# Moving the row-maximum transfers of an attention and recurrent-gate kernel from the SyncE queue to the ScalarE queue

## The chip, the cores and the metric

The kernel runs on one core of one Trainium2 chip. The metric is the device time of one execution in microseconds (us). Three runs of the kernel before gave 1063.71, 1065.08 and 1067.06 us.

## What is computed

For 16 sequences of 512 tokens with 256 features: attention over 16 heads of width 16 in windows (each block of 128 queries sees its own and the previous block of 128 keys, with a linear position bias), a residual and a layer norm; then a recurrent cell whose steps are the 16 sequences, an output layer, a second residual and a second layer norm.

```python
qkv = jnp.einsum('bse,fe->bsf', x, w_in)
...
scores = jnp.where(valid, einsum('bhnqd,bhnkd->bhnqk', qb, k2) * scale + bias, -jnp.inf)
p = jax.nn.softmax(scores, axis=-1)
...
x = _layernorm(x + attention(x))
def step(c, xt):
    ft = sigmoid(xt @ wf.T + c @ uf.T + bf)
    it = sigmoid(xt @ wi.T + c @ ui.T + bi)
    gt = tanh(xt @ wc.T + c @ uc.T + bc)
    c = ft * c + it * gt
...
h = tanh(x @ wo.T + c_final @ uo.T + bo)
x = _layernorm(x + h)
```

All is float32. A product of two float32 matrices is made of three passes: each operand is split into a high part (a copy by ScalarE, `..._hi`) and a rest (a subtraction by VectorE, `..._lo`).

## The kernel before

The order of the work on each engine is written out by hand. The main part is a loop of 16 iterations; iteration t has 16 slots. In each slot TensorE makes one piece of the raw scores of sequence t (`raw_scores`, L884) and, six slots later, the final scores of such a piece (`scores`, L906); between the two lies the row maximum. Slots 0 to 3 hold head group 0, slots 4 to 7 group 1, and so on, and around these pieces the same slots carry the query and key projections of sequence t + 1 (`project_qk`), the attention output and first layer norm of t - 1, and the gates of t - 2.

The path of a group's maximum: VectorE takes the maximum of each row of the masked raw scores (`maxima`, L652) into `max_q`. When a group's four pieces are done, TensorE transposes `max_q` (`max_transpose`, L893), and ScalarE negates the result into `max_rows`, 16 rows of 128 (`max_row`, L433). Two DMAs (L265, `max_to_stack`) then put these rows as one more row, ROW_MAX, into `Qs`, the stacked left operand; the final scores thereby come out with the maximum already subtracted, and ScalarE takes their exponential (`exps`, L427). GpSimd masks it (`window`, L348 and L350) and TensorE multiplies it with V (`values`, L925). `scores` of a group waits for the semaphore `maxrow[g]`, which both DMAs raise. The negation stands in slots 4, 8 and 12 for groups 0, 1 and 2, and in slot 0 of the next iteration for group 3.

SyncE (SP) issues every DMA, one behind the other in its own order: in iteration t the maximum of group 3, the store of `y` (x1_dram), the load of `x_res`, the loads of `Qs` and `Ks` from `parts_dram` (`stack`, 8 DMAs per group, L257), the stores of `qk_parts` to `parts_dram` (4 DMAs, L244), and the maxima of groups 0, 1 and 2 between these. A wait in that order holds up all that stands behind it.

What ScalarE does right behind each negation: in slot 0 the two copies `x1_hi` of the transposed layer-norm output (L450), then `qk_hi` (L410), the copy of a projection of the next sequence, then the exponentials of slot 1; in slot 4 `qk_hi` of the third projection; in slot 8 `v_out` (L417), in slot 12 a gate's tanh (L459). VectorE subtracts behind ScalarE's copies (`x1_lo`, `qk_lo`, both L625). TensorE waits for two of these results in particular:

```python
raw_scores:     wait(pe, red_done, 32, t, 8 * g + 2 * s + odd - 1)
slot 5:         freed(pe, (qklo_done, 4, t + 1, 3))
                project_qk(t + 1, 3, Y)
```

that is, the raw scores of a slot wait for the maxima of the slot before (their PSUM bank is used again), and the fourth projection waits until VectorE has read the third one out of bank Y. Y is also freed for the gates of slot 9 by `v_out`.

Of the kernel before, what the change touches and what calls it, by code (L numbers as in the profile page):

```python
# [27 lines left out]
ROW_MAX = ROW_BIAS + 2  # L28
# [12 lines left out]
def build(nc, x, xt, w_in, w_out, w_gates, u_gates, b_gates, w_o, u_o, b_o, in_c, pos_bias, tile_rows, out):  # L41
    F32, F32R, BF16 = mybir.dt.float32, mybir.dt.float32r, mybir.dt.bfloat16
    ACT, ALU, AX = mybir.ActivationFunctionType, mybir.AluOpType, mybir.AxisListType
    ctx = ExitStack()
    with ctx:
        def sb(name, shape, dt=F32):
            return ctx.enter_context(nc.sbuf_tensor(name, shape, dt))

        def sem(name):
            return ctx.enter_context(nc.semaphore(name))  # L50
# [9 lines left out]
        Qs = sb("Qs", [128, H // 2, S], F32R)  # L60
# [7 lines left out]
        max_rows = sb("max_rows", [16, 128], F32R)  # L68
# [57 lines left out]
        maxrow = [sem(f"maxrow{g}") for g in range(QUADS)]  # L126
# [13 lines left out]
        exp_done, ctx_done, maxrow_done, v_done, qkhi_done, othi_done, x1hi_done, gate_done, chi_done, xhi_done = (  # L140
            sem(n) for n in ("exp_done", "ctx_done", "maxrow_done", "v_done", "qkhi_done", "othi_done", "x1hi_done",
                             "gate_done", "chi_done", "xhi_done"))
# [20 lines left out]
        def real(t):  # L163

            return 0 <= t < B

        def wait(eng, s, per, t, k):

            if t < 0:
                return  # L170
            k, t = (per, B - 1) if t >= B else (k, t)
            if per * t + k > 0:
                eng.wait_ge(s, per * t + k)

        def before(t, g):

            return (t, g - 1) if g else (t - 1, QUADS - 1)
# [29 lines left out]
        def _(sp):  # L207
# [29 lines left out]
            def parts_to_dram(t, c):  # L237

                for g in (2 * c, 2 * c + 1):
                    wait(sp, stacked[g], 16 * STACK_DMAS, t - 2, 16 * STACK_DMAS)  # L240
                for which in range(2):
                    wait(sp, qklo_done, 4, t, 2 * c + which + 1)
                    for part in range(2):
                        sp.dma_start(parts_dram[t % 2, c, which, :, part, :, :],  # L244
                                     qk_parts[:, c, which, part, :].bitcast(F32)).then_inc(parts_out[c][which], 16)

            def stack(t, g):

                c, b = g // 2, 2 * (g % 2)
                wait(sp, sc_ready, 32, t - 1, 8 * g + 8)  # L250
                for which in range(2):
                    wait(sp, parts_out[c][which], 32, t, 32)
                for which, (dst, groups) in enumerate(((Qs, ROWS_Q), (Ks, ROWS_K))):
                    src = parts_dram[t % 2, c, which].rearrange("(b o) l d s -> o (l d) b s", o=2)
                    for odd in range(2):
                        for r, part, n in groups:
                            sp.dma_start(dst[64 * odd + r:64 * odd + r + n * D, 2 * g:2 * g + 2, :].bitcast(F32),  # L257
                                         src[odd, part * D:(part + n) * D, b:b + 2, :]).then_inc(stacked[g], 16)

            def max_to_stack(t, g):  # L260

                wait(sp, maxrow_done, 4, t, g + 1)
                for odd in range(2):
                    r = 64 * odd + ROW_MAX
                    sp.dma_start(Qs[r:r + 1, 2 * g:2 * g + 2, :].bitcast(F32),  # L265
                                 max_rows[8 * odd:8 * odd + 8, :].bitcast(F32)).then_inc(maxrow[g], 16)

            def load_xt(t):
                wait(sp, xlo_done, 2, t - 1, 2)
                sp.dma_start(xt_raw[:, :, :], xt[t].rearrange("(c p) s -> p c s", p=128)).then_inc(xt_in, 16)  # L270

            def iteration(t):
                p1, p2, n1, now = real(t - 1), real(t - 2), real(t + 1), real(t)
                if p1: max_to_stack(t - 1, 3)
                if p2:
                    wait(sp, x1_done, 4, t - 2, 4)
                    sp.dma_start(x1_dram[t - 2].rearrange(tok, p=128), y[:, :, :]).then_inc(x1_out, 16)
                if p1:
                    wait(sp, y_done, 2, t - 2, 2)
                    sp.dma_start(x_res[:, :, :], x[t - 1].rearrange(tok, p=128)).then_inc(xres_in, 16)  # L280
                if now: stack(t, 2)
                if n1: parts_to_dram(t + 1, 0)
                if now:
                    max_to_stack(t, 0)
                    stack(t, 3)
                if n1: parts_to_dram(t + 1, 1)
                if now: max_to_stack(t, 1)
                if n1: stack(t + 1, 0)
                if now: max_to_stack(t, 2)
                if n1: stack(t + 1, 1)  # L290
                if real(t + 3): load_xt(t + 3)

# [8 lines left out]
            for t in range(B + 2):  # L301
                iteration(t)
# [91 lines left out]
        def _(act):  # L394
            sc = nc.scalar
# [33 lines left out]
            def max_row(t, g):  # L429
                pt, pg = before(t, g)  # L430
                wait(act, maxrow[pg], 16 * MAXROW_DMAS, pt, 16 * MAXROW_DMAS)
                wait(act, mt_ready, 4, t, g + 1)
                sc.activation(max_rows[:, :], CTX[0:16, 0:128], ACT.Copy, scale=-1.0).then_inc(maxrow_done, 1)  # L433

            def ctx_out(t, g):
                wait(act, pv_ready, 4, t, g + 1)
                wait(act, ct_ready, 4, t, g)
                sc.activation(ctx_raw[:, :], CTX[:, :], ACT.Copy).then_inc(ctx_done, 1)  # L438
# [30 lines left out]
            def iteration(t):  # L469
# [7 lines left out]
                if p1: max_row(t - 1, 3)  # L477
# [11 lines left out]
                if now: max_row(t, 0)  # L489
# [10 lines left out]
                if now:  # L500
                    max_row(t, 1)
                    v_out(t, 1, Y)
# [763 lines left out]
```

## Time and profile before

| what | value |
|---|---|
| median of three runs | 1065.08 us (1063.71 to 1067.06) |
| profiled execution | 1063.56 us |
| its span, first to last instruction | 1061.8 us |
| TensorE (PE) busy | 941.6 us, 89% |
| VectorE (DVE) busy | 766.2 us, 72% |
| ScalarE (ACT) busy | 551.6 us, 52% |
| GpSimd (POOL) busy | 361.9 us, 34% |
| mean granted TensorE clock | 0.966 |

The profiled execution is 1.5 us below the median. Its span leaves out 1.8 us before the first and behind the last instruction. An engine's busy share is a mean over the whole span; DMA issues do not count as busy, so a ScalarE or SyncE that issues DMAs does not show it there. Times within the trace are microseconds from the start of the span.

### The profile page before, as it was taken

How to read it: one execution, taken by the hardware profiler on the slowest of the kernel's cores; microseconds unless marked ns; L12 is line 12 of the kernel's file. 1: busy time of each engine (PE TensorE's matmuls, PEld its weight loads, DVE VectorE, ACT ScalarE, POOL GpSimd, SP SyncE). 2: the span in 40 equal slices, each digit the busy share in tenths (PEclk: the TensorE clock that was granted, in tenths of full speed). 3: DMA queues.
4: the chain of work that ended last, by engine and by line, in shares of the span. 5: the costliest groups of instructions: out<-in, count | busy, mean ns of one | idle time of the engine just before them, and what ended most of it. 6: DMA issues, size and time to landing. Idle time of an engine off the chain costs nothing.

```text
span 1061.8 us, 22111 instructions
## 1 busy us (share of the span) xinstructions
PE 941.6 (89%) x7576; PEld 710.8 (67%) x7576; DVE 766.2 (72%) x2882; ACT 551.6 (52%) x1101; POOL 361.9 (34%) x621
## 2 busy tenths in 40 slices
PE   3278899999999999999999999999999989788995
PEld 2155667676767676767676767676767757567884
DVE  6367667878786868686868686868787777336885
ACT  5044545555555555555555555555555454414876
POOL 2024333333333333333333333334343333300443
PEclk9688989999999999999999999999999999899998
DMA  6845353535353544445353536262626240103664
GB/s 191 188 136 153 114 152 92 159 94 157 104 150 111 140 121 119 142 111 151 99 158 93 157 88 160 84 176 81 180 61 165 77 100 2 41 20 99 189 209 139
DMA packets 92942, 131.74 MB, mean 124 GB/s; under 512 B 12008, under 2 KB 46696, under 8 KB 92832
## 3 DMA queue, kind: packets, MB, share of 16 engines
q1 hardware_dynamic: 92832, 130.34, 43.5%
q8 instruction: 61, 1.00, 0.4%
q14 instruction: 49, 0.40, 0.1%
HBM read 78.84 MB, written 50.33 MB: 122 GB/s over the span
## 4 chain that ended last, share of the span: by engine, by line
PE 57%; DVE 17%; ACT 9%; POOL 6%; issue 5%; SPq 3%; DMA 2%; ACTq 0%; POOLq 0%; DVEq 0%
PE bank L868 34%; PE bank L925 8%; PE bank L884 7%; DVE bank L652 5%; PE bank L906 3%; PE bank L933 3%; POOL Pt L348 2%; ACT Pt L427 2%; POOL Pt L350 2%; DVE y L694 2%; PE bank L964 2%; DVE gate L707 2%; DVE max_q L652 1%; ACT oT L444 1%; DVE c L709 1%
## 5 line engine op out<-in xcount | busy, mean ns | idle before, releaser
L652 DVE CUSTOM_DVE_ANT_0 bank<-bank,mask 128x256 f32<-128x256 f32 (+1 forms) x1024 | 368.7, 422 | 155.3 <-PE bank L884 154.1
L348 POOL TENSOR_SCALAR_AFFINE_SELECT Pt<-Pt 128x512 f32<-128x512 f32 x256 | 169.4, 662 | 588.0 <-ACT Pt L427 588.0
L427 ACT ACTIVATE Pt<-bank 128x512 f32<-128x512 f32 (+1 forms) x512 | 250.9, 545 | 170.0 <-PE bank L906 169.9
L884 PE MATMUL bank<-Ks,Qs 58*128 58x256 f32 (+1 forms) x1024 | 141.5, 336 | 43.6 <-DMA Ks<-parts_dram 23.4
L884 PEld LDWEIGHTS bank<-Ks,Qs 58*128 58x128 f32 x1024 | 84.1, 189 | 130.4 <-issue 88.0
L868 PE MATMUL bank<-x1T,Wg 128*128 128x512 f32 x576 | 158.6, 412 | 1.6 <-DVE x1T L625 1.6
L868 PE MATMUL bank<-cT,Ug 128*128 128x512 f32 x576 | 152.0, 401 | 3.7 <-DVE cT L625 3.7
L350 POOL TENSOR_SCALAR_AFFINE_SELECT Pt<-Pt 128x384 f32<-128x384 f32 x256 | 149.3, 583 | 0.0
L652 DVE DVE_READ_ACCUMULATOR2_ANT max_q<- 128x1 f32 x1024 | 144.3, 141 | 0.0
L925 PE MATMUL bank<-Pt,Vp 128*32 128x256 f32 (+1 forms) x2048 | 115.7, 369 | 12.1 <-POOL Pt L350 12.0
L868 PEld LDWEIGHTS bank<-cT,Ug 128*128 128x128 f32 x576 | 106.0, 190 | 26.2 <-DVE cT L625 4.1
L868 PE MATMUL bank<-xT,Win 128*128 128x512 f32 x384 | 110.7, 427 | 13.2 <-DVE Win L625 11.4
L868 PEld LDWEIGHTS bank<-x1T,Wg 128*128 128x128 f32 x576 | 101.8, 189 | 30.2 <-issue 9.1
L906 PE MATMUL bank<-Qs,Ks 59*128 59x256 f32 (+1 forms) x1024 | 100.6, 268 | 5.4 <-DMA Qs<-max_rows 5.4
L925 PEld LDWEIGHTS bank<-Pt,Vp 128*32 128x32 f32 x2048 | 61.8, 113 | 59.2 <-POOL Pt L350 16.8
L459 ACT ACTIVATE gate<-bank,bias_half 128x512 f32<-128x512 f32 x64 | 44.0, 689 | 97.2 <-PE bank L868 61.5
L868 PEld LDWEIGHTS bank<-xT,Win 128*128 128x128 f32 x384 | 71.7, 200 | 28.8 <-issue 11.8
L906 PEld LDWEIGHTS bank<-Qs,Ks 59*128 59x128 f32 x1024 | 84.4, 191 | 7.3 <-DMA Qs<-max_rows 5.7
L625 DVE SCALAR_TENSOR_TENSOR qk_parts<-bank,qk_parts 128x512 fp32r<-128x512 f32 x64 | 44.3, 692 | 46.2 <-ACT qk_parts L410 46.1
L410 ACT ACTIVATE qk_parts<-bank 128x512 fp32r<-128x512 f32 x64 | 38.3, 598 | 73.6 <-PE bank L868 73.6
L438 ACT ACTIVATE ctx_raw<-bank 128x512 f32<-128x512 f32 x64 | 38.5, 602 | 38.9 <-PE bank L925 38.9
L868 PE MATMUL bank<-Win,xT 128*128 128x256 f32 x384 | 54.9, 293 | 0.0
(101 smaller groups left out, 1121.4 us busy)
## 6 DMA issues: line engine op xcount, KB each, us to landing
parts_dram<-qk_parts SPq DMA_DIRECT2D x128, 256.0 KB
Qs<-parts_dram SPq DMA_DIRECT2D x128, 128.0 KB, 2.6
Ks<-parts_dram SPq DMA_DIRECT2D x128, 128.0 KB, 2.8
xt_raw<-in_xt SPq DMA_DIRECT2D x16, 512.0 KB, 3.8
Qs<-parts_dram SPq DMA_DIRECT2D x128, 64.0 KB, 2.6
Ks<-parts_dram SPq DMA_DIRECT2D x128, 64.0 KB, 2.7
x_res<-in_x SPq DMA_DIRECT2D x16, 512.0 KB, 6.1
x_dram<-y SPq DMA_DIRECT2D x16, 512.0 KB, 3.3
```

The source lines that it names most:

```text
L348: gp.affine_select(out=p4[:, :, 0:128], in_=p4[:, :, 0:128], compare_op=ALU.is_ge, fill=0.0, base=0, pattern=[[0, 4], [1, 128]], channel_m ...
L350: gp.affine_select(out=p4[:, 0:3, 128:256], in_=p4[:, 0:3, 128:256], compare_op=ALU.is_ge, fill=0.0, base=0, pattern=[[0, 3], [-1, 128]], ...
L410: sc.activation(qk_parts[:, k // 2, k % 2, 0, :], bank[:, :], ACT.Copy, scale=float(D) ** -0.5 if k % 2 == 0 else 1.0).then_inc(qkhi_done, 1)
L427: sc.activation(probabilities(g, 2 * pair + odd)[:, S * a:S * a + n], SC[odd][:, 0:n], ACT.Exp).then_inc(exp_done, 1)
L438: sc.activation(ctx_raw[:, :], CTX[:, :], ACT.Copy).then_inc(ctx_done, 1)
L459: ins = sc.activation(gate[:, which, :], bank[:, :], ACT.Tanh, bias=bias_half[:, which, j:j + 1], scale=0.5)
L625: return ve.scalar_tensor_tensor(out_, in_, scale, hi.bitcast(F32), op0=ALU.mult, op1=ALU.subtract)
L652: ins = ve.tensor_tensor_reduce(out=raw, in0=raw, in1=mask[:, keys], scale=1.0, scalar=MASKED, op0=ALU.add, op1=ALU.max, accum_out=max_q[: ...
L868: ins = te.matmul(out_, w, m, start=(first and n == 0), stop=(last and n == len(todo) - 1))
L884: ins = te.matmul(MX[odd][:, 256 * (n % 2):256 * (n % 2) + 256][:, keys], Qs[rows, 2 * g + pair, n * WIN:(n + 1) * WIN], Ks[rows, 2 * g + ...
L906: ins = te.matmul(SC[odd][:, 256 * (j % 2):256 * (j % 2) + width], Ks[rows, 2 * g + pair, j * WIN:(j + 1) * WIN], Qs[rows, 2 * g + pair, j ...
L925: ins = te.matmul(CTX[32 * hh:32 * hh + 32, j * WIN:j * WIN + width], Vp[:, j, PITCH * h:PITCH * h + 32], probabilities(g, hh)[:, 256 * j: ...
```

## The change

The two transfers of a group's maximum leave the SyncE program and are issued by ScalarE, directly behind the negation that makes the rows. ScalarE first waits for its own negation (a DMA reads memory that the negation must have written). Number, size and semaphores of the transfers stay.

```diff
-            def max_to_stack(t, g):
-
-                wait(sp, maxrow_done, 4, t, g + 1)
-                for odd in range(2):
-                    r = 64 * odd + ROW_MAX
-                    sp.dma_start(Qs[r:r + 1, 2 * g:2 * g + 2, :].bitcast(F32),
-                                 max_rows[8 * odd:8 * odd + 8, :].bitcast(F32)).then_inc(maxrow[g], 16)
-
...
             def iteration(t):
                 p1, p2, n1, now = real(t - 1), real(t - 2), real(t + 1), real(t)
-                if p1: max_to_stack(t - 1, 3)
...
                 if now:
-                    max_to_stack(t, 0)
                     stack(t, 3)
                 if n1: parts_to_dram(t + 1, 1)
-                if now: max_to_stack(t, 1)
                 if n1: stack(t + 1, 0)
-                if now: max_to_stack(t, 2)
                 if n1: stack(t + 1, 1)
...
                 sc.activation(max_rows[:, :], CTX[0:16, 0:128], ACT.Copy, scale=-1.0).then_inc(maxrow_done, 1)
+                wait(act, maxrow_done, 4, t, g + 1)
+                for odd in range(2):
+                    r = 64 * odd + ROW_MAX
+                    sc.dma_start(Qs[r:r + 1, 2 * g:2 * g + 2, :].bitcast(F32),
+                                 max_rows[8 * odd:8 * odd + 8, :].bitcast(F32)).then_inc(maxrow[g], 16)
```

ScalarE in slot 0 of an iteration in the middle of the loop, before: the negation of group 3 (`max_rows`), the copies `x1_hi` and `qk_hi`, the exponentials (`Pt`) of slot 1.

```order
L433 ACTIVATE max_rows<-bank 16x128 [waits mt_ready,maxrow2]
L450 ACTIVATE x1T<-bank 128x512 [waits xt_ready,f_ready]
L450 ACTIVATE x1T<-bank 128x512 [waits xt_ready]
L410 ACTIVATE qk_parts<-bank 128x512 [waits qk_ready,q_parts_out0]
L427 ACTIVATE Pt<-bank 128x384 [waits sc_ready] x2
```

The same place of ScalarE in the changed kernel (its lines are 7 to 12 lower).

```order
L421 ACTIVATE max_rows<-bank 16x128 [waits mt_ready,maxrow2]
L425 DMA Qs<-max_rows 1x8x128 [waits maxrow_done]
L425 DMA Qs<-max_rows 1x8x128
L443 ACTIVATE x1T<-bank 128x512 [waits xt_ready,f_ready]
L443 ACTIVATE x1T<-bank 128x512 [waits xt_ready]
L398 ACTIVATE qk_parts<-bank 128x512 [waits qk_ready,q_parts_out0]
L415 ACTIVATE Pt<-bank 128x384 [waits sc_ready] x2
```

The two DMAs and the wait for the negation now stand ahead of `x1_hi`, `qk_hi` and all that follows. In slots 4, 8 and 12 they stand in the same way behind the negation; slot 4 of the changed kernel:

```order
L421 ACTIVATE max_rows<-bank 16x128 [waits mt_ready,maxrow3]
L425 DMA Qs<-max_rows 1x8x128 [waits maxrow_done]
L425 DMA Qs<-max_rows 1x8x128
L398 ACTIVATE qk_parts<-bank 128x512 [waits qk_ready,q_parts_out1]
L452 ACTIVATE gate<-bank,bias_half 128x512 [waits f_ready,c_done]
```

Here the copy `qk_hi` of the third projection stands behind them, and before it stood directly behind the negation. SyncE at the change from one iteration to the next, before:

```order
L270 DMA xt_raw<-in_xt 128x2x512 [waits xlo_done]
L265 DMA Qs<-max_rows 1x8x128 [waits maxrow_done]
L265 DMA Qs<-max_rows 1x8x128
L277 DMA x_dram<-y 128x4x256 [waits x1_done]
L280 DMA x_res<-in_x 128x4x256 [waits y_done]
L257 DMA Qs<-parts_dram 32x2x512 [waits k_parts_out1,q_parts_out1,sc_ready]
```

The changed kernel has there `xt_raw`, `x_dram`, `x_res` and the loads of `stack` alone; the order of what is left on SyncE is as before, and `x_dram` waits only for the layer norm (`x1_done`).

## Rows read from the trace of the kernel before

**Rows 1.** The page, part 1: span, and busy time of two engines.

```profile
span 1061.8 us, 22111 instructions
PE 941.6 (89%) x7576; PEld 710.8 (67%) x7576; DVE 766.2 (72%) x2882; ACT 551.6 (52%) x1101; POOL 361.9 (34%) x621
```

**Rows 2.** Waits over the span: waiter, releaser, us in total, times, longest.

```profile
PEld bank L906 <- DMA Qs<-max_rows: 5.7, 2, 3.9
```

**Rows 3.** Longest wait of the DMA queue of SP over the span, same columns.

```profile
SPq L265 <- ACT max_rows L433: 343.9, 63, 12.7
```

**Rows 4.** Instructions on one tile or line: ns min/median/max, first and last start.

```profile
L265 SPq DMA_DIRECT2D Qs<-max_rows x128: 625/642/792, 55.0 to 905.7; - x128
...
L280 SPq DMA_DIRECT2D x_res<-in_x x16: 442/506/1547, 91.8 to 906.9; - x16
```

**Rows 5.** Timeline of ACT: start, duration, instruction [idle before, its releaser]; one iteration.

```profile
523.08 0.25 ACT L433 ACTIVATE max_rows<-bank 16x128 fp32r<-16x128 f32 x1
523.42 1.09 ACT L450 ACTIVATE x1T<-bank 128x512 fp32r<-128x512 f32 x2
525.25 0.60 ACT L410 ACTIVATE qk_parts<-bank 128x512 fp32r<-128x512 f32 x1 [0.74 <-PE bank L868]
...
537.12 0.60 ACT L410 ACTIVATE qk_parts<-bank 128x512 fp32r<-128x512 f32 x1 [0.45 <-PE bank L868]
...
551.02 0.60 ACT L417 ACTIVATE Vp<-bank 128x512 f32<-128x512 f32 x1 [0.57 <-PE bank L868]
...
566.33 0.69 ACT L459 ACTIVATE gate<-bank,bias_half 128x512 f32<-128x512 f32 x1 [1.86 <-PE bank L868]
```

**Rows 6.** Timeline of the DMA issues of SP in the same iteration.

```profile
523.36 1.31 SPq L265 DMA_DIRECT2D Qs<-max_rows  x2
524.71 0.44 SPq L277 DMA_DIRECT2D x_dram<-y  x1
525.20 1.50 SPq L280 DMA_DIRECT2D x_res<-in_x  x1
...
536.69 1.36 SPq L265 DMA_DIRECT2D Qs<-max_rows  x2
```

**Rows 7.** Timeline of DVE in the same iteration.

```profile
524.05 1.29 DVE L625 SCALAR_TENSOR_TENSOR x1T<-bank,x1T 128x512 fp32r<-128x512 f32 x2 [0.22 <-ACT x1T L450]
525.88 0.69 DVE L625 SCALAR_TENSOR_TENSOR qk_parts<-bank,qk_parts 128x512 fp32r<-128x512 f32 x1 [0.54 <-ACT qk_parts L410]
...
527.97 0.14 DVE L652 DVE_READ_ACCUMULATOR2_ANT max_q<- 128x1 f32 x1
...
537.75 0.69 DVE L625 SCALAR_TENSOR_TENSOR qk_parts<-bank,qk_parts 128x512 fp32r<-128x512 f32 x1 [0.88 <-ACT qk_parts L410]
```

**Rows 8.** Timeline of PE in the same iteration.

```profile
528.17 0.49 PE L884 MATMUL bank<-Ks,Qs 58*128 58x128 f32 x3 [0.44 <-DVE max_q L652]
...
538.96 1.66 PE L868 MATMUL bank<-xT,Win 128*128 128x512 f32 x6
...
552.92 1.67 PE L868 MATMUL bank<-x1T,Wg 128*128 128x512 f32 x6
```

**Rows 9.** Timelines of SP and PE in the second iteration (t = 1).

```profile
97.19 3.24 SPq L244 DMA_DIRECT2D parts_dram<-qk_parts  x4
100.48 1.50 SPq L265 DMA_DIRECT2D Qs<-max_rows  x2
...
108.00 0.50 PE L906 MATMUL bank<-Qs,Ks 59*128 59x256 f32 x4 [3.66 <-DMA Qs<-max_rows]
```

**Rows 10.** Timelines of PE and ACT in the last iteration and behind it.

```profile
855.13 0.49 PE L884 MATMUL bank<-Ks,Qs 58*128 58x128 f32 x3 [0.44 <-DVE max_q L652]
...
904.78 0.25 ACT L433 ACTIVATE max_rows<-bank 16x128 fp32r<-16x128 f32 x1
...
907.53 0.80 PE L906 MATMUL bank<-Qs,Ks 59*128 59x256 f32 x4 [1.70 <-DMA Qs<-max_rows]
910.22 3.22 PE L925 MATMUL bank<-Pt,Vp 128*32 128x256 f32 x32 [1.90 <-POOL Pt L350]
```

## The prediction

> **What bounds the kernel now.** I read the page's busy shares first. TensorE is busy for 89% of the span and ScalarE for 52% [rows 1], so ScalarE seems to have room for 128 DMA issues. A mean share does not say whether the room lies where the issues are put, so the timelines decide below.
>
> Next the waits: who is served late by the queue that the change empties? SyncE waits 343.9 us for the negation [rows 3], but a queue that waits costs nothing unless somebody waits for it. TensorE waits for the maximum's transfers only twice, 3.9 us at the longest [rows 2]: once in the second iteration and once behind the loop [rows 9, 10]. In the 13 iterations between, these transfers land in time, and taking SyncE out of their way can win nothing there.
>
> Then the timelines of one iteration in the middle of the loop, engine by engine because the loop repeats one pattern. In rows 5 to 8 the reader is to see how close behind each negation ScalarE's next work follows, and who waits for that work.
>
> **What an issue costs.** On SyncE one of these DMAs takes 642 ns in the median, 625 to 792 [rows 4], and a pair 1.31 to 1.50 us from the first start to the last end [rows 6, 9]. It begins 0.03 us after the negation's end (523.08 + 0.25 against 523.36). No row shows ScalarE issuing a DMA. The lower end is nothing (the issue would not hold up the activations behind it); the upper is two of the dearest issue of a load, 2 x 1.55 = 3.1 us [rows 4]. I take what the same transfer costs on SyncE, 1.31 us in slot 0 and 1.36 in slot 4 [rows 6], as it is the same instruction with the same shape, and I take it as blocking, since the rows of an engine follow its program's order. With 0.03 us ahead and, my estimate, 0.05 behind until the next activation starts, ScalarE is closed for about 1.4 us after each of the 64 negations, 90 us in all. The wait for its own negation is the 0.03.
>
> **Slot 0, exposed.** Before, the copies of the layer-norm output start at 523.42, on the heels of the negation [rows 5]. Now they start at 523.36 + 1.31 + 0.05 = 524.72, 1.30 later. VectorE's two subtractions follow them: 524.05 becomes 525.35, and with 1.29 for both they end at 526.64 instead of 525.34. Behind them VectorE had 0.54 us of idle time [rows 7], which swallows that much. The next subtraction needs ScalarE's copy of the projection, which starts at about 525.75 instead of 525.25 and ends at 526.35, so VectorE itself is last: 526.58 instead of 525.88, 0.70 later. The four maxima of slot 1 follow without a gap and end 0.7 later than 528.11; TensorE waits for exactly these, already with an idle 0.44, and starts at 528.17 [rows 7, 8]. **0.7 us each** in iterations 3 to 14: 12 x 0.7 = 8.4.
>
> **Slot 4, exposed.** The copy of the third projection starts at 537.12 after 0.45 of idle time [rows 5]. The pair would end at 536.69 + 1.36 = 538.05 [rows 6], so the copy starts at 538.10 and ends at 538.70. VectorE's subtraction, which starts when the copy ends (537.75) and takes 0.69 [rows 7], ends at 539.42 instead of 538.44. TensorE's fourth projection writes the same bank and now starts at 538.96 [rows 8]; it would start at about 539.47. **0.5 us each** in iterations 2 to 14: 13 x 0.5 = 6.5. ScalarE and VectorE have caught up before slot 6, but TensorE has lost the time.
>
> **Slots 8 and 12, covered.** In slot 8 ScalarE is idle for 0.57 before the copy of V at 551.02 [rows 5]; that copy goes 0.8 later and ends at about 552.44, and the gates of slot 9 take its bank at 552.92 [rows 8]. TensorE's own projection and gate work covers it with 0.45 to spare; were it gone, the price is 0.8 in each iteration. In slot 12 the idle time is 1.86 [rows 5], more than 1.4.
>
> **The ends.** Iteration 15 has no projection and so no idle time on VectorE between: the whole 1.3 reaches TensorE at 855.13 [rows 10]; its slot 4 I put at the 0.5 of the others. Behind the loop the exponentials that feed the values at 910.22 go 1.3 later, and these wait for GpSimd already [rows 10]. Together 3.1. In the first two iterations three more negations are followed closely; at 0.7 each, 2.1.
>
> **The gain.** In the second iteration the pair is issued at 100.48 behind four stores of `qk_parts`, and TensorE gets it at 108.00, after 3.66 us of waiting [rows 9]; behind the loop it is there 2.5 us after the negation's end (905.03 to 907.53) [rows 10]. On ScalarE's queue it has nothing ahead of it. With 2.5 the wait vanishes, but the 0.9 that slot 4 of this iteration costs comes off: 3.66 - 0.9 = 2.8. If the pair lands as late as before, the gain is nothing. The wait of 1.70 behind the loop [rows 10] stays, since nothing was ahead of the pair there.
>
> The Trainium skill, "DMA: Bandwidth & Descriptors", section "Issuing engines are not separate DMA queues", says that transfers issued by different engines share the same 16 DMA engines and that a second issuing engine saves only issue time; by that the gain of 2.8 would be nothing and the sum 2.8 higher. The rows speak for a place in the line, 7.5 us against 2.5, and I keep the 2.8.
>
> The other moves I cost at nothing. The store of `y` no longer waits behind the pair and is issued up to 2 us earlier, `x_res` after it; nobody waits for either. The loads of `Qs` and `Ks` wait for the scores themselves, in the same slots as before, and TensorE never waits for them in the loop.
>
> **Sum.** 8.4 + 6.5 + 3.1 + 2.1 - 2.8 = 17.3 us. The profiled execution took 1063.56, so 1080.9; I say **1081**. The median of the runs is 1.5 above that execution. A change under about 0.3%, 3.2 us, can't be told from none.
>
> **The rivals.**
>
> *The issue holds up nothing, faster.* If the pair closes ScalarE for less than 0.63 us (0.09 between the negation and the copies plus VectorE's 0.54 [rows 5, 7]), slot 0 hides it, and slot 4, which bears nearly 1.0, all the more. Then only the wait of 3.66 in the second iteration is left to count, and it goes: 1063.56 - 3.7 = 1059.9. For it: nothing in the trace shows ScalarE issuing. Against it: on SyncE not one of the 128 took under 0.625 [rows 4]. Chance 0.08.
>
> *The stalls are absorbed.* TensorE waits elsewhere in each iteration, and a delay in slot 1 could shorten a later wait; with most of the 14.9 us of slots 0 and 4 gone and the gain kept, 1063 to 1067. Against it: the waits that I can follow end on work that TensorE's own earlier results start, so they move along. Chance 0.10.
>
> *The two queues stand in each other's way.* In slot 0 SyncE will issue the store of `y` and the load of `x_res` as soon as the layer norm is done, hence beside ScalarE's pair. If one issue must wait for the other, ScalarE waits for the rest of 0.44 + 0.51 in the median (the rest is some 0.25), and of 0.44 + 1.50 where the load takes long (some 1.2) [rows 4, 6]. Slot 0 passes on all of it: 12 x 0.25 to 12 x 1.2, 3 to 14 us more, 1084 to 1095. Against it: nothing on SyncE alone can show it. Chance 0.15. The Trainium skill, "Perfetto Trace Analysis", section "DMA Instruction — HWDGE (DVE, Sync)", has the descriptor generator locked for one issue at a time and shared by two engines' queues, and the time of waiting for the lock inside the profiled duration; by that rule this rival holds.
>
> *An issue on ScalarE is dearer.* Each 0.1 us more on a pair costs 0.2 in each iteration, 2.6 in all; from about 1.9 us on slots 8 and 12 pay as well. A pair of 1.95 gives 1081 + 0.6 x 26 = 1097 and a little more, one of 3.1 well over 1110. Chance 0.07.
>
> **How the numbers follow.** The forecast itself has 0.60: 1081, from 1074 to 1088 by pairs of 1.28 to 1.50 and by the gain being kept or not. The range takes in the lock and the moderately dear issue above, and below a pair of 0.8 (slot 4 free, slot 0 nearly): 1066 to 1100. Left out are the faster case, half of the absorbed one and the dearest issues, under 0.2. Faster by over 0.3%: 0.08. Within 0.3%: the absorbed case, 0.10. Slower: 0.60 + 0.15 + 0.07 = 0.82.
>
> **What would show it.** Right: ScalarE's rows have two DMAs of some 0.64 us behind each negation; in slot 0 the copies start 1.4 us after the negation's end, not 0.09; TensorE's wait for the maxima in slot 2 grows from 0.44 to about 1.1; before the fourth projection a new wait of 0.5 for VectorE's subtraction; iterations 1.2 us longer; the wait of 3.66 gone. Wrong: iterations of the same length, or new waits in slots 8 and 12, or a pair in slot 0 that is longer than those in slots 4, 8 and 12.

## The result and the profile after

The changed kernel takes 1091.2 us in the median of four runs (1086.88 to 1095.22) against 1065.99 for the kernel before: a ratio of 1.0239 (95% interval 1.0182 to 1.0295), some 25 us slower. The forecast was 17 us slower. The profiled execution is one of the longer ones, 1095.04 us; that of the kernel before, 1063.56, is one of the shorter ones.

The page of the changed kernel, parts 1 and 3, answers to [rows 1]; in part 3 (packets, MB, share of the 16 DMA engines' time) a queue, q10, has come up that carries the moved transfers:

```profile
span 1093.2 us, 22111 instructions
PE 952.4 (87%) x7576; PEld 714.3 (65%) x7576; DVE 761.9 (70%) x2882; ACT 546.6 (50%) x1101; POOL 361.5 (33%) x621
...
q1 hardware_dynamic: 90784, 129.81, 41.1%
q10 hardware_dynamic: 2048, 0.53, 0.2%
```

ScalarE's busy share has even fallen, although it now issues 128 DMAs: the issues are not counted. They show in the view of the tile `max_rows` (ns min/median/max, first and last start), which answers to [rows 4]:

```profile
L425 ACTq DMA_DIRECT2D Qs<-max_rows x128: 627/627/1223, 55.6 to 934.1; - x128
```

So an issue on ScalarE costs what it costs on SyncE, 0.63 us against 0.64. The waits over the span (waiter, releaser, us in total, times, longest) answer to [rows 2]:

```profile
ACT qk_parts L398 <- issue: 18.5, 13, 1.4
PEld bank L899 <- DMA Qs<-max_rows: 11.0, 12, 4.1
PEld bank L861 <- DVE qk_parts L618: 10.7, 15, 1.9
PEld bank L861 <- DVE x1T L618: 8.0, 13, 1.9
```

The first row is ScalarE closed in slot 4 (closed: it issues DMAs and can run nothing else), 1.4 us in 13 iterations; the third is what TensorE pays for it before the fourth projection; the fourth is a new wait before the second one. None of these has a counterpart of that size before. And the second row was not forecast: TensorE now waits for the maximum's transfers 12 times instead of 2. Of its 11.0 us some 4 are behind the loop, where the wait was 1.70 before [rows 10].

One iteration in the middle of the loop, ScalarE's timeline (start, duration, instruction, idle time before), against [rows 5]:

```profile
536.32 0.25 ACT L421 ACTIVATE max_rows<-bank 16x128 fp32r<-16x128 f32 x1
536.60 1.28 ACTq L425 DMA_DIRECT2D Qs<-max_rows  x2
537.99 1.09 ACT L443 ACTIVATE x1T<-bank 128x512 fp32r<-128x512 f32 x2 [1.42 <-PE bank L957]
...
550.86 1.31 ACTq L425 DMA_DIRECT2D Qs<-max_rows  x2
552.28 0.60 ACT L398 ACTIVATE qk_parts<-bank 128x512 fp32r<-128x512 f32 x1 [1.45 <-issue]
```

SyncE's issues in the same slot 0, against [rows 6]:

```profile
535.81 0.38 SPq L268 DMA_DIRECT2D x_dram<-y  x1
536.24 0.51 SPq L271 DMA_DIRECT2D x_res<-in_x  x1
```

The copies of the layer-norm output start 1.42 us behind the negation, as forecast. But the store of `y` and the load of `x_res`, 512 KB each, are now issued before the pair (the two DMAs of one group's maximum) and not behind it. TensorE's timeline, of that iteration and of an earlier one, against [rows 8]:

```profile
252.10 1.06 PE L957 MATMUL bank<-ident,y 128*128 128x128 f32 x8 [0.89 <-DVE y L687]
...
255.56 1.65 PE L861 MATMUL bank<-xT,Win 128*128 128x512 f32 x6 [0.38 <-DVE x1T L618]
257.54 0.32 PE L877 MATMUL bank<-Ks,Qs 58*128 58x128 f32 x1 [0.32 <-DVE max_q L645]
258.30 0.49 PE L877 MATMUL bank<-Ks,Qs 58*128 58x128 f32 x3 [0.44 <-DVE max_q L645]
259.58 0.80 PE L899 MATMUL bank<-Qs,Ks 59*128 59x256 f32 x4 [0.79 <-DMA Qs<-max_rows]
260.30 2.95 PE L918 MATMUL bank<-Pt,Vp 128*32 128x256 f32 x32
...
542.10 0.49 PE L877 MATMUL bank<-Ks,Qs 58*128 58x128 f32 x3 [0.44 <-DVE max_q L645]
542.56 0.50 PE L899 MATMUL bank<-Qs,Ks 59*128 59x256 f32 x4
542.99 1.72 PE L918 MATMUL bank<-Pt,Vp 128*32 128x256 f32 x32
```

Before the scores of slot 2 TensorE idles for 0.38 + 0.32 + 0.44 = 1.14 us where it was 0.44: the 0.7 of the forecast in size. It does not lie where it was forecast: the wait of 0.44 has stayed, and two new ones stand ahead of it, before the second projection (for VectorE's `x1_lo`) and before the first of the raw scores. Then, in the first of the two, TensorE waits 0.79 more for the pair, and the values behind that take 2.95 us instead of 1.72. The pair lands 6.8 us after its negation there and 5.5 to 6.8 in every iteration from 3 on; before it was 2.5 in most. The windows view (window, its length, busy times of the five engines, granted TensorE clock, DMA share, GB/s) says why the values are slow:

```profile
224.00:253.00 29.00, 26.67 (x233) 20.28 (x232) 23.26 (x94) 15.39 (x33) 10.89 (x18) 1.00 0.27 77
253.00:262.00 9.00, 7.07 (x46) 4.30 (x48) 7.38 (x26) 4.47 (x9) 2.17 (x4) 0.86 0.86 215
```

The granted clock is at its upper level (2.4 GHz) up to 253 and at 0.86 in the mean of the next 9 us, so partly at the lower (1.2 GHz). In iterations 3 to 14 the clock falls twice, for 3.4 us each, where before it did not fall at all. Both times TensorE had just waited for the pair, 0.79 and 0.57 us; behind a wait of 0.75 in iteration 5 it did not fall.

Where the 31.4 us of the profiled execution come from, by the ends of the negations of slot 0 (us; the last column is the first experiment below):

| stretch | before | changed | store held |
|---|---|---|---|
| start to slot 0 of iteration 2 | 136.97 | 137.61 | 141.07 |
| 13 iterations from there | 714.56 | 738.73 | 728.05 |
| iteration 15 | 53.50 | 57.07 | 56.38 |
| behind the loop | 156.75 | 159.82 | 157.43 |

The first of the 13 iterations, iteration 2, is no clean comparison: before and in the changed kernel the clock is at its lower level for some 6 us of it (57.9 and 58.4 us long), with the store held it is not (56.2). From iteration 3 to 14 the changed kernel takes 23.7 us more than before.

### The profile page after: what moved, and what is told of

It reads as the page before. It is cut to its first block, busy times and chain, and to the rows that moved or that the text cites. A ratio compares the mean times of both kernels' runs of the same rounds, so it can differ in the third digit from the quotient of the medians.

```text
span 1093.2 us, 22111 instructions
## 1 busy us (share of the span) xinstructions
PE 952.4 (87%) x7576; PEld 714.3 (65%) x7576; DVE 761.9 (70%) x2882; ACT 546.6 (50%) x1101; POOL 361.5 (33%) x621
## 4 chain that ended last, share of the span: by engine, by line
PE 51%; DVE 14%; ACT 13%; POOL 6%; DMA 5%; issue 5%; ACTq 3%; SPq 2%; POOLq 0%; DVEq 0%
PE bank L861 29%; PE bank L918 8%; PE bank L877 5%; ACT Pt L415 5%; DMA Qs<-max_rows 4%; DVE bank L645 3%; ACTq L425 3%; PE bank L926 3%; PE bank L899 3%; POOL Pt L336 2%; POOL Pt L338 2%; DVE qk_parts L618 1%; DVE gate L700 1%; ACT oT L437 1%; DVE c L702 1%
## 5 line engine op out<-in xcount | busy, mean ns | idle before, releaser
L645 DVE DVE_READ_ACCUMULATOR2_ANT max_q<- 128x1 f32 x1024 | 141.9, 139 | 0.0
L918 PE MATMUL bank<-Pt,Vp 128*32 128x256 f32 (+1 forms) x2048 | 119.1, 376 | 13.1 <-POOL Pt L338 12.7
```

The lines of the kernel that those rows point to most:

```text
L645: ins = ve.tensor_tensor_reduce(out=raw, in0=raw, in1=mask[:, keys], scale=1.0, scalar=MASKED, op0=ALU.add, op1=ALU.max, accum_out=max_q[: ...
L918: ins = te.matmul(CTX[32 * hh:32 * hh + 32, j * WIN:j * WIN + width], Vp[:, j, PITCH * h:PITCH * h + 32], probabilities(g, hh)[:, 256 * j: ...
```

## The experiments

The theory after the result: two costs, ScalarE closed in slots 0 and 4, and a late landing of group 3's pair because SyncE, no longer held by the pair, sends 1 MB ahead of it. The rivals: the closing alone makes the loss, or all four pairs cost alike. The ratios are to runs of the kernel before made together with each experiment, 1065.5 to 1065.7 us in the median. `on_act(t, g)` in the diffs says which pairs ScalarE issues; the others are issued by SyncE where they were.

**The store held back.** The changed kernel, with SyncE's old order of arrival restored in slot 0:

```diff
+                if p1: wait(sp, maxrow[3], 16 * MAXROW_DMAS, t - 1, 16 * MAXROW_DMAS)
                 if p2:
                     wait(sp, x1_done, 4, t - 2, 4)
```

> As the changed kernel, but SyncE holds the store of y and the load of x_res in slot 0 until the pair of group 3 has landed. Theory: the 25 us have three parts, ScalarE closed for 1.4 us in slots 0 and 4 (about 1.1 us per iteration), the group 3 pair landing 5.5 to 6.8 us after its negation because 1 MB is now issued ahead of it (0.3 us per iteration), and TensorE's clock falling to its lower level behind the longest of these waits. Held, the pair lands 2.5 us after the negation, TensorE no longer waits for it in the loop, the clock holds there, and the time is 1081 (1078 to 1084). Rival: the closing of ScalarE alone makes the whole loss; then the time stays at 1087 to 1095.

Measured: 1085.41 us (ratio 1.0194, 1.0177 to 1.0211), between theory and rival. TensorE waits for the pair no longer in the loop, only twice in the whole span. Timeline of TensorE, slots 0 to 2:

```profile
536.28 1.63 PE L862 MATMUL bank<-xT,Win 128*128 128x512 f32 x6 [0.35 <-DVE x1T L619]
538.25 0.32 PE L878 MATMUL bank<-Ks,Qs 58*128 58x128 f32 x1 [0.35 <-DVE max_q L646]
539.01 0.49 PE L878 MATMUL bank<-Ks,Qs 58*128 58x128 f32 x3 [0.44 <-DVE max_q L646]
```

The closing is left by itself: iterations of 55.9 us against 54.7, and 15.2 us more than before over iterations 3 to 14. In these the clock does not fall, and they take 8.5 us less than in the changed kernel; 3.2 of those are waits of TensorE for the pair, the rest lies largely about the two falls of the clock. But the profiled execution of the changed kernel is one of the longer ones. The medians differ by 5.8, and with two of the changed kernel's four runs 8 us below the other two, this difference is not clear of the noise. That the late landing costs time in the changed kernel rests on its trace and on the run with the late landing by itself, below; how much it costs there is not settled.

The total is 4 above the 1081 of the theory. The loss against the kernel before, 19.7 us, is what the prediction's costs of the closing come to without its gain: 8.4 + 6.5 + 3.1 + 2.1 = 20.1.

**Group 3 on SyncE**, `on_act`: `g != 3`.

> Group 3's pair (slot 0) stays on SyncE as before, the three others go to ScalarE. Theory: what is left is slot 4, 0.45 us in 13 iterations, and under 1 us at the ends: 1072 (1070 to 1075), no wait for the maximum's transfers in the loop. Rival, all four pairs cost alike: 1066 + 25 x 3/4 = 1085.

Measured: 1071.57 us (1.0056, 1.0035 to 1.0077), as the theory said. Iterations take 55.2 us, 0.5 more than before, and TensorE's timeline shows where:

```profile
541.36 1.65 PE L877 MATMUL bank<-xT,Win 128*128 128x512 f32 x6 [0.43 <-DVE qk_parts L634]
```

That is slot 4's price, before the fourth projection.

**Group 0 on SyncE**, `on_act`: `g != 0`.

> Group 0's pair (slot 4) stays on SyncE, the three others go to ScalarE. Theory: slot 4's 0.45 us in 13 iterations and 0.6 in the last come off the changed kernel, the wait of 3.7 us in the second iteration comes back: about 1087, 1082 to 1092, the wait of 0.45 before the fourth projection gone. Rival, the delay of slot 4 lies in the shadow of slot 0 and costs nothing of its own: no faster than the changed kernel, 1091 to 1095.

Measured: 1081.49 us (1.015, 1.0134 to 1.0165), half a microsecond below the range. Undisturbed iterations take 55.4, 0.7 more than before: slot 0's price. Iterations 7 and 9 take 59.3 and 60.1; these have the two longest waits for the pair in the loop, 0.98 and 1.69 us, and the clock falls at both. In iteration 7 the pair itself took 2.39 us, one DMA of it 1.73, while SyncE issued nothing; why is open. Slot 0's and slot 4's prices add up: 0.7 + 0.5 = 1.2, the 55.9 of the held store.

**Groups 1 and 2 alone on ScalarE**, `on_act`: `g in (1, 2)`, and the same **from the third iteration on** (`and t >= 2`).

> Only the pairs of groups 1 and 2 (slots 8 and 12) go to ScalarE, the others stay on SyncE. Theory: ScalarE is closed for the same 1.4 us, but there the work behind it waits longer anyway: no difference to before in the loop, at most 1.5 us from the first two iterations, 1065 to 1068. Rival, all four pairs cost alike: 1066 + 25 / 2 = 1078.

> As the run with groups 1 and 2 on ScalarE, which was 3 us above before, but from the third iteration on only. Theory: slots 8 and 12 cost nothing in the loop, the 3 us came from the first two iterations, where less work covers the closing of ScalarE and the clock is at its lower level for longer: 1065 to 1067, as before. Rival: they come from the loop or from its end: 1069.

Measured: 1068.94 us (1.0026, 1.0012 to 1.0041), 0.9 above the range, and 1065.17 us (0.9991, 0.998 to 1.0002), as the theory said. Both have iterations of 54.7 us: slots 8 and 12 are covered. The 3 us of the first come from the first two iterations, as they go when these are left as before. Windows of the stretch from 40 to 140 us, of the first kernel:

```profile
40.00:140.00 100.00, 78.53 (x583) 54.72 (x583) 61.19 (x287) 39.44 (x83) 28.18 (x50) 0.78 0.50 130
```

and of the second:

```profile
40.00:140.00 100.00, 76.88 (x602) 54.59 (x603) 65.98 (x305) 42.58 (x88) 30.40 (x54) 0.84 0.54 138
```

A granted clock of 0.78 against 0.84, and 583 matmuls done by then against 602. Before, the stretch also has 0.84.

**The late landing by itself.** Everything stays on SyncE and ScalarE issues nothing; group 3's pair only changes places with the store and the load:

```diff
-                if p1: max_to_stack(t - 1, 3)
                 if p2:
                     ...
                     sp.dma_start(x_res[:, :, :], x[t - 1].rearrange(tok, p=128)).then_inc(xres_in, 16)
+                if p1: max_to_stack(t - 1, 3)
```

> All pairs stay on SyncE, ScalarE issues nothing; only group 3's pair moves on SyncE behind the store of y and the load of x_res. Theory: the late landing is a matter of what is issued ahead on the shared DMA engines, not of ScalarE's queue; the pair lands 5.5 us or more after the negation, TensorE, which here comes to the scores some 5 us after it, waits 0.5 to 1.5 us in most iterations, the clock falls behind the longest waits: 1075 to 1090, iterations of 55.2 to 57. Rival: ScalarE's queue is served worse than SyncE's; then the pair lands after 2.5 us here too, iterations of 54.7 and 1066.

Measured: 1091.4 us (1.0222, 1.0196 to 1.0248), above the range and as slow as the whole change. The profiled execution, 1097.01, is the longest of the four; its iterations take 57.4 us in the middle, and the clock falls nine times between iterations 3 and 14. Its waits, and then its timelines of SyncE and TensorE in one iteration, where the negation ended at 307.99:

```profile
PEld bank L906 <- DMA Qs<-max_rows: 24.3, 15, 4.3
```

```profile
307.23 0.38 SPq L276 DMA_DIRECT2D x_dram<-y  x1
307.66 0.50 SPq L279 DMA_DIRECT2D x_res<-in_x  x1
308.20 1.65 SPq L265 DMA_DIRECT2D Qs<-max_rows  x2
```

```profile
312.82 0.49 PE L884 MATMUL bank<-Ks,Qs 58*128 58x128 f32 x3 [0.44 <-DVE max_q L652]
315.59 0.60 PE L906 MATMUL bank<-Qs,Ks 59*128 59x256 f32 x4 [2.27 <-DMA Qs<-max_rows]
316.12 3.21 PE L925 MATMUL bank<-Pt,Vp 128*32 128x256 f32 x32
```

The pair lands 5.9 to 7.6 us after the negation, on SyncE's queue as on ScalarE's. So the queue is not what makes it late; what is issued ahead of it is. Whether the store or the load does more was not tried. Here nothing delays TensorE in slot 1, so it comes to the scores earlier and waits longer (24.3 us against 11.0). In the changed kernel the closing of slot 0 hides 0.7 us of each of these waits: the two costs do not add up (19.7 us with the store held and 25.9 here, against 25.2 for both).

**The gain at the start.** Before, one pair is late in the second iteration [rows 9]. Two ways to take that wait away: this pair alone from ScalarE (`on_act`: `(t, g) == (1, 0)`), or on SyncE ahead of the four stores:

```diff
+                if t == 1: max_to_stack(t, 0)
                 if n1: parts_to_dram(t + 1, 0)
                 if now:
-                    max_to_stack(t, 0)
+                    if t != 1: max_to_stack(t, 0)
                     stack(t, 3)
```

> As the kernel before, with one pair alone (group 0 of the second iteration) issued by ScalarE. Theory: the pair no longer stands behind four stores on SyncE's queue; the wait of 3.66 us goes, 0.9 comes back before the fourth projection, 2 to 3 us less: 1063. Rival: the first two iterations are set by the clock's level there, which differs from run to run, and 2 us less waiting for one transfer is not seen: 1065 to 1067.

> All on SyncE as before, but in the second iteration the pair of group 0 stands ahead of the four stores of qk_parts instead of behind them. Theory: it lands 2.5 us after the negation, the wait of 3.66 us goes and nothing is closed on ScalarE; the stores go 3 us later, their readers are an iteration away: 1062 to 1063, the fastest of all. Rival: TensorE then waits for something else in that iteration or the clock hides it: 1065 to 1067.

Measured: 1065.07 us (0.9998, 0.9985 to 1.0011), as the rival said, and 1069.48 us (1.0036, 1.0024 to 1.0048), above theory and rival. No gain, and a loss. With the pair on ScalarE, the timeline of ScalarE:

```profile
101.54 1.88 ACTq L441 DMA_DIRECT2D Qs<-max_rows  x2
103.53 0.60 ACT L413 ACTIVATE qk_parts<-bank 128x512 fp32r<-128x512 f32 x1 [2.02 <-issue]
```

of SyncE:

```profile
98.40 3.20 SPq L247 DMA_DIRECT2D parts_dram<-qk_parts  x4
```

and of TensorE:

```profile
104.91 1.72 PE L877 MATMUL bank<-xT,Win 128*128 128x512 f32 x6 [2.33 <-DVE qk_parts L634]
...
109.76 0.80 PE L915 MATMUL bank<-Qs,Ks 59*128 59x256 f32 x4 [2.41 <-DMA Qs<-max_rows]
```

TensorE still gets the rows 8.2 us after the negation, no sooner than the 7.6 of the kernel before. The pair takes 1.88 us here, its first DMA 1.22. That is not the work of SyncE's stores: it is the first DMA that ScalarE issues in this execution, and the first one takes 1.22 to 1.24 us in all nine traces in which ScalarE issues any, in five of them while SyncE issues nothing. One of the five is the run with group 0 on SyncE, ScalarE and SyncE between 66 and 73 us:

```profile
69.06 1.89 ACTq L441 DMA_DIRECT2D Qs<-max_rows  x2
```

```profile
70.52 1.72 SPq L260 DMA_DIRECT2D Qs<-parts_dram  x4
```

With the pair ahead of the stores it lands after 2.5, but the stores and the loads behind them go later, the next group's pair stands behind these, and TensorE waits for that one:

```profile
121.93 0.80 PE L907 MATMUL bank<-Qs,Ks 59*128 59x256 f32 x4 [5.72 <-DMA Qs<-max_rows]
```

**More issues in slot 12.** From the third iteration on only group 2's pair goes to ScalarE, with two more transfers of the same rows to a scratch tensor behind it (the diff leaves out the scratch tensor and a wait for its transfers ahead of the next negation):

```diff
+                    for odd in range(2):
+                        sc.dma_start(spare[t, odd], max_rows[8 * odd:8 * odd + 8, :].bitcast(F32)).then_inc(spare_out, 16)
```

> From the third iteration on only group 2's pair (slot 12) goes to ScalarE, and behind it two more DMAs of the same rows to a scratch tensor that nobody reads, so ScalarE is closed there for 4 x 0.64 + 0.1 = 2.7 us instead of 1.4. Theory: slot 12 is covered up to the 1.86 us that the gate behind it waits anyway, so now 0.8 us per iteration are exposed, and the exponentials, GpSimd and the values behind that gate pass all of it on: 14 x 0.84 = 12 us, 1077 (1074 to 1079), the gate 2.7 us after the negation. Rival: the cover of slot 12 is longer than the gate's wait, or ScalarE's activations pass its DMA issues: 1065 to 1067.

Measured: 1071.84 us (1.006, 1.0043 to 1.0076), between the two. The issues to the scratch tensor are cheaper than I had put them, as the view of `max_rows` in this kernel says:

```profile
L444 ACTq DMA_DIRECT2D Qs<-max_rows x28: 627/627/1237, 180.9 to 899.8; - x28
L447 ACTq DMA_DIRECT2D spare<-max_rows x28: 270/400/1587, 182.8 to 901.0; - x28
```

In most iterations the gate starts 2.3 us behind the negation, not 2.7, and 2.3 - 1.86 = 0.4 are exposed; the iterations take 55.1, 0.4 more than before. With that duration, known only afterwards, the theory holds: slot 12 covers 1.86 us and not more (14 x 0.4 = 5.6 us; 6.2 measured).

**The closing without the first two iterations.** All pairs on ScalarE with the store held, from the third iteration on (`on_act`: `t >= 2`, and SyncE's wait for the pair as in the first experiment).

> All pairs on ScalarE and the store of y held until group 3's pair has landed, but from the third iteration on only; the first two iterations as before. Theory: the 4 us by which the run with the held store lay above its 1081 came from the first two iterations; without them 13.5 us in the loop, 2.2 and 0.7 in the last iteration and 0.7 behind it stay: 1065.5 + 17 = 1082.5 (1081 to 1084). Rival: the start differs by chance alone and the 4 us are elsewhere: 1085 to 1086.

Measured: 1084.56 us (1.0175, 1.0159 to 1.0191), between theory and rival and only 0.9 below the run with the store held throughout. So the 4 us by which that run lay above 1081 are not shown to come from the first two iterations. The prediction's costs from the third iteration on, 8.4 + 6.5 + 3.1 = 18.0, come close to the 18.9 measured. Its iterations are 55.9 again.

No run is faster than the kernel before by more than the noise.

## Why the prediction was right or wrong

**What an issue costs** was right: 0.63 us on ScalarE, 1.28 to 1.33 a pair, blocking. Only the first pair of the execution took 1.89.

**Slot 0 and slot 4, exposed** were right in size: 0.7 us (group 0 on SyncE) and 0.5 (group 3 on SyncE), together 1.2 (store held). In slot 4 the path was right too, a new wait of 0.46 before the fourth projection. In slot 0 it was only in part: the working has the whole delay arrive at the maxima before slot 2, where the wait was to grow from 0.44 to 1.1. That wait stayed at 0.44; half of the delay arrives earlier, at the second projection, which waits for `x1_lo`, and half at the first matmul of the raw scores behind it. The working also lets VectorE start at 526.58, before its own subtractions end at 526.64: by its rows the delay is 0.76, not 0.70.

**Slots 8 and 12, covered** was right in the loop; slot 12's cover of 1.86 showed its edge under more issues. In the first two iterations these two slots cost 3 us, and I had counted 2.1 for all three negations there.

**The ends.** Iteration 15 came out 1.7 us longer in the run with the closing from the third iteration on (55.17 against 53.50), where 1.8 had been counted. Behind the loop the two runs with the store held lie 0.7 and 3.3 above before, so the 1.3 counted there is not settled.

**The step that failed** is "The other moves I cost at nothing. The store of `y` no longer waits behind the pair and is issued up to 2 us earlier, `x_res` after it; nobody waits for either." Nobody waits for them, but the pair waits behind them: 1 MB ahead of 8 KB. It now lands 5.5 to 6.8 us after the negation instead of 2.5, in many iterations past the point at which TensorE wants it, and behind some of these waits the clock is down for some 3 us. By itself this costs as much as the whole change (26 us). On top of the closing it costs the 5.8 us between the held store's 1085.4 and the 1091.2 measured, which four runs of each do not set clear of the noise. The same oversight left the wait behind the loop unchanged ("since nothing was ahead of the pair there"); there too the store and the load now go first, and the wait grew from 1.70 to 3.97.

**The rest of the miss**, from 1081 to the held store's 1085.4, needs no new mechanism. The gain of 2.8 did not come, and the sum was added to one execution, 1063.56, that lies 2.4 below the median of the runs before, 1065.99: together 5.2, a little more than the 4.4 that are missing.

**The gain** of 2.8 is not seen. In the changed kernel the wait of 3.66 itself is gone, as forecast; SyncE, ScalarE and TensorE in the second iteration:

```profile
96.73 3.30 SPq L244 DMA_DIRECT2D parts_dram<-qk_parts  x4
```

```profile
102.20 1.28 ACTq L425 DMA_DIRECT2D Qs<-max_rows  x2
```

```profile
107.70 0.63 PE L899 MATMUL bank<-Qs,Ks 59*128 59x256 f32 x4
```

The negation comes later there, the pair is issued 2.2 us after the last store's issue and lands 3.8 us after its negation. But the stretch up to slot 0 of iteration 2 takes 0.6 us more than before and not 0.7 less (2.1 - 2.8). The traces of three runs whose first two iterations are as before put that point at 137.0 to 138.7, so one trace of each cannot settle it. Where the pair alone was moved and the negation fell among the stores, it landed after 8.2 us and the time stayed the same. "On ScalarE's queue it has nothing ahead of it" was true of the queue and not of the transfer. The rule that I weighed there and set aside, of the Trainium skill, "DMA: Bandwidth & Descriptors", section "Issuing engines are not separate DMA queues", agrees with that run: other queue, same DMA engines, no gain. My rows, 7.5 us against 2.5, told of what was under way and not of the place in a line.

**The rivals.** The issues are not free and the stalls are not absorbed. That the two queues stand in each other's way is not seen on ScalarE: in slot 0 SyncE's issue of `x_res` overlaps the pair's first DMA by 0.14 us in nearly every iteration, and the pair takes the 1.28 us that it takes elsewhere. In iteration 2 SyncE issues the store of `y` wholly within the time of that DMA, and neither takes longer than usual; only `x_res` beside the second DMA took 0.77 us there instead of 0.51. The Trainium skill, "Perfetto Trace Analysis", section "DMA Instruction — HWDGE (DVE, Sync)", has the descriptor generator locked for one issue at a time, with the wait for it inside the profiled duration; no issue of ScalarE in these traces is shown to be longer for it.

**The range** of 1066 to 1100 held 1091 by luck: the rivals that had stretched it to there did not happen, and the forecast's own 1074 to 1088 did not hold it. The 1074 follows from no term either; a pair of 1.28 takes off 1.3 us.

## What to carry to other kernels

A DMA issue closes the engine that issues it, here for 0.63 us, and the busy shares do not show it: before moving one, look in the timeline at how closely the engine's next work follows and who waits for that. A queue that waits also holds back what stands behind it; when the wait is taken out, ask what now runs ahead, and whether a small transfer that somebody waits for comes behind it on the same DMA engines. Costs can also hide one another, so a cost measured alone is not what is saved by taking it away.

## What was not expected of the hardware

A transfer of 8 KB in two DMAs landed 2.45 us after its negation with nothing ahead, and 5.5 to 7.6 us after it behind 1 MB, whether it was issued on the queue of the large transfers or on another.

The first DMA that ScalarE issued in an execution took 1.22 to 1.24 us instead of 0.63, in all nine traces in which it issued any.

A wait of 0.6 to 0.8 us of TensorE, in a loop in which it already idled for 1.1 us a little earlier, was followed by some 3 us at the lower level of the clock twice in the profiled execution; waits of 0.1 to 0.75 in others of the iterations 3 to 14 were not. With the store held, without such waits, the clock did not fall in these iterations. The changed kernel's four runs fall into two pairs 8 us apart, with a mean granted clock of 0.956 and 0.959 against 0.961 and 0.962. What sets them apart is open: the two falls in the profile of a slower one, 6.8 us at half the clock, can have cost 3.4 us at the most, by my estimate (what took 6.8 us there would have taken 3.4).
